# Reordering the work of VectorE, GpSimd, ScalarE and TensorE in a cross-attention block: one extraction behind another, a norm in another stage, side work of the opening in other places

### What is the reference?

```python
xq = layer_norm(x, qn_w, qn_b)
ctx = layer_norm(context, cn_w, cn_b)
q = (xq @ q_w).reshape(B, N, H, D)
kv = (ctx @ kv_w).reshape(B, M, 2, H, D)
k, v = (kv[:, :, 0], kv[:, :, 1])
attn = jnp.einsum('bnhd,bmhd->bhnm', q, k) * scale
neg = -jnp.finfo(attn.dtype).max
attn = jnp.where(xa_mask[:, None, :, :], neg, attn)
attn = jax.nn.softmax(attn, axis=-1)
out = jnp.einsum('bhnm,bmhd->bnhd', attn, v).reshape(B, N, C)
out = out @ proj_w + proj_b
x = x + out
h = layer_norm(x, n2_w, n2_b)
h = jax.nn.gelu(h @ fc1_w + fc1_b, approximate=False) @ fc2_w + fc2_b
return x + h
```

### Which lines change?

In `between` DVE computes the low part of chunk 0 of the MLP (`g_low(u, 0)`) ahead of the two `xt_low`, and the moments of block i + 3 follow its statistics at once. On POOL the norm and the biases of blocks 2 and 3 leave `second`: only `inv_std(3)` stays; `centre(3)` and `normalise(3)` run in `attend(1)` once the second norm of block 0 is done, and each `add_bias(i + 1)` runs in `between(i)`. In `opening` DVE's second side of the keys, the statistics of block 2 and `q_low(1)` stand at other places among the reduces, and the q projection of block 1 comes behind the transposed maxima on PE, its high part behind `max_rows(0)` on ACT. The split of fc2 on ACT moves in between the exponentials of `first`. The offset of the fc1 bias is computed in two halves, one in `opening` and one in `second`. The maxima's DMA of block 0 goes ahead of one DMA of mask rows. In `second` `q_low(2)` goes ahead of the statistics of block 3. No instruction on data is added but the second half of the 128x8 bias addition.

```diff
@@ -287,14 +287,14 @@
             q_rows(0, 1)
             k_rows_of_group(0, 2)
             k_rows_of_group(0, 3)
+            max_rows(0)
             mask_of_group(0, 2)
-            max_rows(0)
             sp.wait_ge(s["q_lo_done"], 2)
             q_rows(0, 2)
             attend_rows(0)
             max_rows(1)
             sp.wait_ge(s["fc1_w_done"], KC)
-            sp.wait_ge(s["fc1_bias_psum"], 1)
+            sp.wait_ge(s["fc1_bias_psum"], 2)
             load_x(4)
             load_x(5)
             attend_rows(1)
@@ -451,13 +451,14 @@
                 o_low(0, 1)
                 mask_rows(2)
                 build_kmax(1)
-                add_bias(2, proj_bias, "xb_done")
-                front_norm(3)
-                add_bias(3, proj_bias, "xb_done")
+                inv_std(3, "")
 
             def attend(i):
                 inv_std(i - 1, "2")
                 pool.wait_ge(s["xn_done2"], i)
+                if i == 1:
+                    centre(3)
+                    normalise(3)
                 add_bias(i - 1, fc2_bias, "xb_done2")
                 scale_denominator(i, 0)
 
@@ -469,9 +470,9 @@
                 o_low(i, 1)
                 if front:
                     mask_rows(i + 2)
+                add_bias(i + 1, proj_bias, "xb_done")
                 if norm:
                     front_norm(i + 3)
-                    add_bias(i + 3, proj_bias, "xb_done")
                 if i % 2 == 0 and i + 2 < BLOCKS:
                     build_kmax((i + 2) // 2)
 
@@ -599,8 +600,6 @@
                 xt_high(1, 0)
                 xt_high(1, 1)
                 split_fc1()
-                q_high(1, 0)
-                q_high(1, 1)
                 act.wait_ge(s["v_psum"], B)
                 act.wait_ge(s["ones_ready"], 3)
                 for e in range(2):
@@ -608,13 +607,17 @@
                                                 ST[0][0:MK, :, :].rearrange("p a (h e d) -> p e (a h) d", e=2, d=D)[:, e],
                                                 ACT.Copy)
                 done.then_inc(s["v_done"], 1)
-                split_fc2()
                 max_rows(0)
+                q_high(1, 0)
+                q_high(1, 1)
 
             def first():
                 act.wait_ge(s["half_done"], 2)
-                for pr in range(4):
-                    exp_pair(0, pr)
+                exp_pair(0, 0)
+                exp_pair(0, 1)
+                split_fc2()
+                exp_pair(0, 2)
+                exp_pair(0, 3)
                 even_numerators(0, 0)
                 exp_pair(0, 4)
                 exp_pair(0, 5)
@@ -810,6 +813,13 @@
                 dve.wait_ge(s["fc1_hi_done"], k + 1)
                 v.scalar_tensor_tensor(fc1_lo[:, k, :], fc1_raw[:, k * HID:(k + 1) * HID], norm_vec[:, 4, k:k + 1],
                                        fc1_hi[:, k, :].bitcast(FP32), ALU.mult, ALU.subtract).then_inc(s["fc1_w_done"], 1)
+
+            def add_fc1_bias(part):
+                cols = slice(part * (FC // 2), (part + 1) * (FC // 2))
+                dve.wait_ge(s["fc1_bias_psum"], part + 1)
+                if part == 0:
+                    dve.wait_ge(s["bias_in"], 48)
+                v.tensor_tensor(fc1_bias[:, cols], ST[1][:, 0, cols], fc1_bias_raw[:, cols], ALU.add).then_inc(s["fc1_bias_done"], 1)
 
             def opening():
                 dve.wait_ge(s["ctx_in"], 16)
@@ -840,7 +850,7 @@
                 load_stats(1)
                 moments(1, "")
 
-                for j in range(KC):
+                def key_sides(j):
                     dve.wait_ge(s["k_hi_done"], j + 1)
                     v.memset(k_hi[:, j, :, M].bitcast(FP32), 0.0).then_inc(s["k_zeroed"], 1)
                     dve.wait_ge(s["k_zeroed"], 2 * j + 1)
@@ -852,26 +862,26 @@
                                     k_hi[:, j].rearrange("p b k -> p (b k)").bitcast(FP32), ALU.subtract).then_inc(s["k_lo_done"], 1)
                     dve.wait_ge(s["k_lo_done"], j + 1)
                     v.memset(k_lo[:, j, :, M].bitcast(FP32), 0.0).then_inc(s["k_zeroed"], 1)
-                    if j == 0:
-                        dve.wait_ge(s["q_bias_psum"], 1)
-                        v.tensor_copy(q_bias[:], ST[1][:, 1, 0:KC]).then_inc(s["q_bias_done"], 1)
-
+
+                key_sides(0)
+                dve.wait_ge(s["q_bias_psum"], 1)
+                v.tensor_copy(q_bias[:], ST[1][:, 1, 0:KC]).then_inc(s["q_bias_done"], 1)
                 reduces(0, 0)
+                key_sides(1)
+                reduces(0, 2)
                 q_low(0, 0)
-                reduces(0, 2)
                 q_low(0, 1)
                 reduces(0, 4)
                 xt_low(1, 0)
                 xt_low(1, 1)
                 reduces(0, 6)
-                reduces(0, 8)
+                for first_unit in (8, 10, 12, 14):
+                    reduces(0, first_unit)
                 load_stats(2)
-                reduces(0, 10)
                 dve.wait_ge(s["xn_done"], 2)
                 moments(2, "")
-                reduces(0, 12)
+                add_fc1_bias(0)
                 q_low(1, 0)
-                reduces(0, 14)
                 q_low(1, 1)
 
             def first():
@@ -899,14 +909,12 @@
                 xt_low(2, 1)
                 newton(0, 1)
                 place_reciprocals(0, 1)
-                dve.wait_ge(s["fc1_bias_psum"], 1)
-                dve.wait_ge(s["bias_in"], 48)
-                v.tensor_tensor(fc1_bias[:], ST[1][:, 0, 0:FC], fc1_bias_raw[:], ALU.add).then_inc(s["fc1_bias_done"], 1)
+                add_fc1_bias(1)
+                q_low(2, 0)
+                q_low(2, 1)
                 load_stats(3)
                 dve.wait_ge(s["xn_done"], 3)
                 moments(3, "")
-                q_low(2, 0)
-                q_low(2, 1)
 
             def attend(i):
                 for k in range(2):
@@ -933,11 +941,11 @@
                 reduces(a, 2)
                 newton(i, 0)
                 place_reciprocals(i, 0)
+                reduces(a, 4)
+                g_low(u, 0)
                 if front:
                     xt_low(i + 2, 0)
                     xt_low(i + 2, 1)
-                reduces(a, 4)
-                g_low(u, 0)
                 newton(i, 1)
                 g_low(u, 1)
                 place_reciprocals(i, 1)
@@ -946,6 +954,8 @@
                 reduces(a, 8)
                 if norm:
                     load_stats(i + 3)
+                    dve.wait_ge(s["xn_done"], i + 3)
+                    moments(i + 3, "")
                 if front:
                     q_low(i + 2, 0)
                 g_low(u, 3)
@@ -954,9 +964,6 @@
                     q_low(i + 2, 1)
                 reduces(a, 12)
                 g_low(u, 4)
-                if norm:
-                    dve.wait_ge(s["xn_done"], i + 3)
-                    moments(i + 3, "")
                 reduces(a, 14)
                 g_low(u, 5)
                 g_low(u, 6)
@@ -1051,7 +1058,7 @@
                     pe.wait_ge(s["exp_done"], PAIRS * i + 1)
                 elif pr == 3:
                     if i == 1:
-                        pe.wait_ge(s["fc1_bias_done"], 1)
+                        pe.wait_ge(s["fc1_bias_done"], 2)
                     elif i > 1:
                         pe.wait_ge(s["out_added"], 2 * i - 2)
                 else:
@@ -1171,26 +1178,32 @@
                 transposes(1, "", "xt_psum", VAL)
                 max_pair(0, 6)
                 project_v(1)
-                pe.wait_ge(s["q_hi_done"], 2)
+                pe.wait_ge(s["q_hi_done"], KC)
                 pe.wait_ge(s["kmax_done"], KC)
                 max_pair(0, 8)
                 project_v(2)
                 project_v(3)
-                project_q(1, 0)
                 max_pair(0, 10)
-                project_q(1, 1)
                 max_pair(0, 12)
                 max_pair(0, 14)
+                pe.wait_ge(s["fc1_in"], 16)
+                for c in range(FC // 2):
+                    last_mm = fc1_offset(c)
+                last_mm.then_inc(s["fc1_bias_psum"], 1)
                 transpose_maxima(0)
+                project_q(1, 0)
+                project_q(1, 1)
 
             def first():
                 pe.wait_ge(s["v_done"], 1)
                 scores(0, 0)
                 pe.wait_ge(s["mask_t_done"], 2)
                 scores(0, 1)
+                pe.wait_ge(s["q_hi_done"], 2 * KC)
                 max_pair(1, 0)
                 scores(0, 2)
                 max_pair(1, 2)
+                pe.wait_ge(s["fc1_bias_done"], 1)
                 scores(0, 3)
                 values(0, 0)
                 max_pair(1, 4)
@@ -1208,16 +1221,13 @@
                 max_pair(1, 14)
 
             def second():
-                pe.wait_ge(s["exp_done"], PAIRS)
-                pe.wait_ge(s["fc1_in"], 16)
-                for c in range(FC // 2):
-                    fc1_offset(c)
                 transpose_maxima(1)
                 pe.wait_ge(s["xn_done"], 3)
                 pe.wait_ge(s["num_even_done"], KC)
```

(1 more changed line is left out.)

### What does the profiler show before the change?

How to read it: one execution, slowest core, us unless ns; L and a number is a source line. 1 busy time by engine, 2 the same in 40 slices (tenths; PEclk the granted TensorE clock), 3 DMA queues, 4 the chain that set the end, 5 groups by cost and what they waited for, 6 DMA issues and landing times.

```text
span 437.3 us, 6226 instructions
## 1 busy us (share of the span) xinstructions
PE 380.2 (87%) x2312; PEld 302.2 (69%) x2312; DVE 275.9 (63%) x583; ACT 239.2 (55%) x338; POOL 177.0 (40%) x128
## 2 busy tenths in 40 slices
PE   0686888648999979997999889997999899979997
PEld 0564556416996669946896679856994799469896
DVE  8887576356557657586557666586538853845622
ACT  3154465526456934676456934585457646863442
POOL 7385532962361623743371525653203520461200
PEclk9999698958999989998999999999999999989999
DMA  8964574763003820165104810184115602000101
GB/s 274 297 144 110 115 209 139 184 141 106 1 18 87 212 70 1 40 167 133 57 2 104 209 58 1 40 203 104 48 29 145 200 1 66 22 0 2 48 1 48
DMA packets 25253, 41.98 MB, mean 96 GB/s; under 512 B 6521, under 2 KB 8621, under 8 KB 25223
## 3 DMA queue, kind: packets, MB, share of 16 engines
q1 hardware_dynamic: 25223, 41.59, 35.7%
HBM read 8.24 MB, written 4.19 MB: 28 GB/s over the span
## 4 chain that ended last, share of the span: by engine, by line
PE 67%; DVE 13%; ACT 10%; issue 4%; POOL 4%; DMA 1%; DVEq 0%; POOLq 0%; ACTq 0%
PE scores L1007 13%; PE scores L1008 12%; PE scores L1009 12%; PE scores L1063 5%; PE heads L1073 4%; PE misc L1085 4%; PE misc L1087 3%; DVE xt_lo L721 2%; DVE neg_max L800 2%; DVE yt_lo L726 2%; ACT g_ring L582 2%; PE misc L1008 2%; PE misc L1007 2%; PE misc L1009 2%; ACT probs L534 1%
## 5 line engine op out<-in xcount | busy, mean ns | idle before, releaser
L576 ACT ACTIVATE probs<-scores,fc_bias 128x512 f32<-128x512 f32 x64 | 44.1, 689 | 87.7 <-PE scores L1009 76.0
L785 DVE TENSOR_TENSOR g_ring<-probs,g_ring 128x512 fp32r<-128x512 f32 x64 | 55.1, 862 | 47.8 <-ACT g_ring L582 47.8
L800 DVE TENSOR_REDUCE neg_max<-misc 128x4 f32<-128x312 f32 x128 | 55.8, 477 | 46.3 <-PE misc L1087 46.0
L1007 PE MATMUL scores<-fc_hi,g_ring 128*128 128x256 f32 x256 | 74.2, 290 | 12.4 <-DVE g_ring L785 12.4
L534 ACT ACTIVATE probs<-scores 78x1024 f32<-78x1024 f32 x56 | 55.3, 1017 | 35.6 <-PE scores L1063 31.5
L1009 PE MATMUL scores<-fc_hi,g_ring 128*128 128x256 f32 x256 | 73.3, 286 | 0.0
L1008 PE MATMUL scores<-fc_lo,g_ring 128*128 128x256 f32 x256 | 73.3, 286 | 0.0
L1007 PEld LDWEIGHTS scores<-fc_hi,g_ring 128*128 128x128 f32 x256 | 49.6, 194 | 17.6 <-DVE g_ring L785 15.6
L352 POOL TENSOR_TENSOR rstd<-var_eps,neg_half 128x4 f32<-128x4 f32 x16 | 16.9, 1058 | 99.3 <-DVE var_eps L716 99.3
L1007 PE MATMUL scores<-yt_hi,fc_hi 128*128 128x512 f32 x112 | 47.4, 423 | 5.0 <-ACT g_ring L582 4.7
L1008 PEld LDWEIGHTS scores<-fc_lo,g_ring 128*128 128x128 f32 x256 | 49.7, 194 | 1.6
(11 more groups left out here) (126 smaller groups left out, 777.5 us busy)
## 6 DMA issues: line engine op xcount, KB each, us to landing
stack<-mask_t SPq DMA_DIRECT2D x24, 624.0 KB
stack<-qt_hi SPq DMA_DIRECT2D x64, 128.0 KB, 3.6
x_all<-x SPq DMA_DIRECT2D x8, 512.0 KB, 4.6
stack<-qt_lo SPq DMA_DIRECT2D x32, 128.0 KB, 3.8
out<-x_all SPq DMA_DIRECT2D x7, 512.0 KB, 3.7
x_all<-fc_w SPq DMA_DIRECT2D x2, 1024.0 KB, 12.0
k_stack<-k_hi SPq DMA_DIRECT2D x32, 19.5 KB, 2.3
probs<-kv_w SPq DMA_DIRECT2D x1, 512.0 KB, 6.0
```

The source lines that it names most:

```text
L576: nc.scalar.activation(g_full[c % 2], hidden(c), ACT.Gelu, bias=fc1_bias[:, c:c + 1]).then_inc(s["g_full_done"], 1)
L785: v.tensor_tensor(g_lo[:, c % GS, :], g_full[c % 2], g_hi[:, c % GS, :].bitcast(FP32), ALU.subtract).then_inc(s["g_lo_done"], 1)
L800: v.tensor_reduce(neg_max[:, tt, 4 * g:4 * g + 4], MISC[u % 2][:, 0:4 * MK].rearrange("p (h k) -> p h k", k=MK), AX.X, ALU.max, negate=Tru ...
L1007: mm(dst, w_hi, a_hi, start=start and c == 0, stop=False, skip_group_check=shared)
```

### How fast was the old version?

| | us |
|---|---|
| median of 3 runs | 440.23 (440.13 to 443.71) |
| profiled execution, its own time | 439.13 |
| its span in the profile | 437.3 |
| PE busy | 380.2 (87%) |
| DVE busy | 275.9 (63%) |
| ACT busy | 239.2 (55%) |
| POOL busy | 177.0 (40%) |

### What was expected?

TensorE was taken to bound the kernel (380 us busy of 437), with time to gain only where it waits. Savings of 7 + 10.5 + 2 + 0.5 = 20 us from 440.2 gave 420.2 us, range 414 to 428.

### What happened to the run time?

The kernel now needs 5.1% less time.

The median is 418.1 us (415.16 to 422.79, four runs), against 440.18 us for the kernel before on the same chip. The ratio is 0.949, with a 95% interval of 0.945 to 0.954: about 22 us less. The profiled execution took 417.38 us, with a span of 415.6 us against 437.3 us.

What follows compares the result with a forecast made beforehand.

Steps and rivals of the forecast that it cites:

- GpSimd's part: Before block 0's second norm: with GpSimd's norm and biases moved away, the deviation follows VectorE's moments at once, about 7 us saved.
- The order of g_low: MLP chunk 0: its low part runs in VectorE's idle time, so five TensorE waits go, counted as 10.5 of 12.4 us.
- The clock: Around the 8.9 us wait, where TensorE's granted clock was 0.5: shorter stalls give back 1 to 3 us, counted as 2.
- The opening: Opening: maxima done some 3 us sooner, key sides later, nothing counted from the 4.3 us wait; 0.5 us came from q_low(2).
- the row maxima of block 0: Opening: the maxima get done some 3 us sooner, but key rows and max rows share one DMA queue; no gain counted.
- the earlier low part of q for block 2: Second step: VectorE's q_low(2) moved earlier, claimed to give 0.5 us.

### Why the time came out close to the forecast, and which steps missed

**The measured outcome and its main cause.** The change made the kernel 22 us faster (440.2 to 418.1 us). The main cause is the order on VectorE in the MLP stages: the low part of chunk 0 is now taken ahead of the two low parts of the transposed x. That edit alone took the kernel from 441.4 to 421.6 us, 19.8 us less. TensorE had stood still five times for it, 12.4 us in all; with the edit alone no such wait is left. The second cause is GpSimd's norm of block 3 and its biases, moved from ahead of the second norm of block 0: alone 433.3 us, 8.1 us less. Together the two gave 414.6 us, 26.8 us less, and the remaining edits took about 4.9 us of that back.

**GpSimd's part, forecast at 7 us: right.** The argument was that the reciprocal deviation could follow VectorE's moments at once. VectorE's wait for it went from 7.44 to 0.46 us, TensorE's from 8.9 to 1.8 us, and the part alone measured 8.1 us (5.6 to 10.1 us by the interval). The norm of 3.8 us that comes back behind it did not start a new wait of that size.

**The order of g_low (the low part of chunk 0 ahead of the two low parts of the transposed x), forecast at 10.5 of 12.4 us: right in mechanism, the term sized too small.** I took 1.9 us off the waits since TensorE then stands close to full, and the waits went whole. The part alone measured 19.8 us. Its profiled spans differ by 18.2 us (437.3 and 419.1 us): 14.6 us in the four middle stages, 1.8 us in the first one, 1.3 us in the last blocks and 0.5 us ahead of them. The periods of two middle stages shrank by 4.5 and 4.2 us, those of the other two by 3.0 us, where each wait was 2.7 us. The rest of the two long ones is the clock: in the kernel before, the granted clock was 0.66 from 155 to 160 us and 0.76 from 203 to 210 us, just behind the wait, so part of these stretches ran at 1.2 and not at 2.4 GHz; with g_low first both read 1.00.

**The clock, forecast at 2 us in one place: mostly in the wrong place, and too small.** I looked for it only at the 8.9 us wait ahead of block 0's second norm, since the slice there read 0.5. With GpSimd's work moved alone this wait was 1.8 us and the granted clock still fell behind it: 0.79 from 83 to 99 us against 0.67 before, worth about 1 us by an estimate from the busy time at the low clock. The stages with the short waits of 2.7 us carried more of it: about 1.5 + 1.3 us in the two long periods, and 1.3 us in the last blocks, where the kernel before read 0.8 in one slice (383 to 394 us) and the kernel with the order of g_low alone read full clock. The Trainium skill, in "TensorE: Matmul & The Clock Gate", Part 1, says that TensorE's clock is gated by recent activity, with a slow and a full level. The traces agree: the levels show as 0.43 us from one product of 512 columns to the next, against 0.23 us at full clock.

**The opening, forecast at 0.5 us gained and nothing lost: this step failed.** Alone, the edits to the opening, the first and the second step made the kernel 1 to 5 us slower (ratio 1.002 to 1.012). They also account for the 4.9 us between the two good parts and the whole change: at the first product of block 0's output projection the whole change stood at 83.21 us and the two good parts at 78.55 us, and the one other edit in which they differ, the moments directly behind the statistics in the later stages, acts only after that. I had expected the row maxima of block 0 some 3 us sooner. I had noted that the second side of the keys starts later behind a reduce, and had looked only at the DMA queue of the key rows for its cost. The maxima were transposed at 42.34 us and not at 40.19 us, 2.15 us later, and that queue was not the reason: it stood idle from 40.1 us until it issued the maxima at 43.59 us. What counts is that the low part of q comes later as well: TensorE waited 3.04 us for it at 26 us, then worked at a granted clock of 0.58 from 29 to 33 us. With the second side of the keys and the first low part of q put back to their old places, the whole change took 410.9 us, 8 us less by the ratios (0.931 against 0.949). The maxima were then transposed at 37.88 us, 2.3 us sooner than in the kernel before, and the first scores started at 42.07 us and not at 46.53 us (45.05 us before), and the q projection of block 2 ran at full clock where it had run at 0.53 (67 to 78 us).

To the earlier low part of q for block 2 I gave 0.5 us. It left TensorE waiting 1.1 us where it had waited 1.4 us: 0.3 us.

**Why the total came close.** The total of 420.2 us is 2 us off because two misses offset each other: the g_low term was about 9 us too small and the opening's cost of about 5 us was absent; the 2 us kept apart for the clock took up a part of the difference. So the closeness of the sum is in part luck: two of its terms were well off, in opposite directions.

**What stays open.** Why the slow stretch falls just at 67 to 78 us in the whole change is not isolated: TensorE was busy for 2.77 of the 5 us ahead of it, where it was busy 4.47 us with the two good parts alone, but no run changed that by itself, so this cause stays open. The mask rows' DMA behind that of the maxima causes a wait of 2.2 us (put ahead again, the wait goes, 415.4 us), yet the time's interval overlaps that of the whole change. Whether the other edits of the opening bring anything is not settled either: with the second side of the keys put back the kernel has a ratio of 0.931 (0.925 to 0.937) against 0.938 (0.933 to 0.943) with none of them. The moments directly behind the statistics were not tried alone. Two traces bound them: from the first scores of block 2 (at 126.23 and 123.17 us) to the end, the whole change, which has them, and the kernel with the two good parts alone, which does not, both take 289.4 us, so over these stages they show no effect on the time.

### What carries over to other kernels?

Where the limiting engine waits for a helper engine, look at what that helper did just before, in its order: if it idled for one input while another job's input was there already, swap the two. Take the clock that a repeated short wait costs into the sum beside the wait itself, and look for it in the stretch behind each wait, not only behind the longest. And when work is shifted in an opening, follow each product of the shifted engine to whoever waits for it: a late low part of q delayed all that came behind it.

### What did the runs show of the hardware that was not expected?

The granted clock fell behind some waits of 2.7 us and not behind others of the same length: two of the four middle stages of the kernel before had periods of 48.98 and 48.74 us, two had 47.46 us. With the waits gone all four took 44.5 us. It also fell behind a wait of 1.8 us that ended at 87 us in the kernel with GpSimd's work moved alone, and did not fall behind the same wait, ended at 92 us, in the whole change (1.00 from 83 to 99 us).

VectorE's subtractions for the low part of a chunk got slower while GpSimd was at work. Their mean rose from 862 to 1049 ns. It was 836 ns with the two good parts alone and 857 ns with the opening's edits alone, so what is left for it is the place of the moments, which sets when GpSimd's norm runs beside VectorE. The timeline after, VectorE and then GpSimd (start us, us):

```profile
119.24 4.58 DVE L788 TENSOR_TENSOR g_ring<-probs,g_ring 128x512 fp32r<-128x512 f32 x2
...
149.36 0.68 DVE L788 TENSOR_TENSOR g_ring<-probs,g_ring 128x512 fp32r<-128x512 f32 x1
...
119.07 1.89 POOL L357 TENSOR_TENSOR xn<-x_all,mv 128x1024 f32<-128x1024 f32 x1
121.04 2.23 POOL L364 TENSOR_TENSOR xn<-xn,rstd 128x1024 f32<-128x1024 f32 x1
...
150.77 1.29 POOL L398 TENSOR_TENSOR o_full<-o_full,den 128x512 f32<-128x512 f32 x1 [4.37 <-DVE den L773]
```

One such subtraction took 0.68 us at 149.36 us, with GpSimd idle beside it; two of them took 4.58 us across GpSimd's two passes over block 4. The Trainium skill, in "SBUF — State Buffer", section "SBUF: two separate sides", says that a VectorE instruction with two inputs in SBUF and a GpSimd instruction that reads SBUF take a shared pair of ports by an exclusive lock for a whole instruction. The trace agrees in kind: VectorE is held for about as long as the two passes last. VectorE's busy time grew by 9.2 us (275.9 to 285.1 us) though the same work was done, and TensorE's sum of waits for the low part of a chunk was 1.4 us all the same.
